# A fused eight-core transformer kernel: the first layer's attention outputs turned by DMA transposes of bf16 halves instead of by TensorE

## The chip, the cores and the metric

One Trainium2 chip runs the program on all 8 of its cores, with no traffic between them. The time of an execution is that of the slowest core, in microseconds of device time. Every core computes the first attention layer for all 16 sequences and the rest for its own two, so all cores do nearly the same work.

## What is computed

Two layers, each of gated cross-attention and a gated expert network, over 16 sequences of 56 tokens with 128 channels, and a context of 1500 rows of 128 channels for each sequence. The part that the change touches is the first attention:

```
q = _split_heads(Q @ Wq + bq, NUM_HEADS, QK_LEN)          # 16 heads of 64
k = _split_heads(K @ Wk + bk, NUM_HEADS, QK_LEN)
v = _split_heads(V @ Wv + bv, NUM_HEADS, V_LEN)
scores = jnp.einsum('bhqd,bhkd->bhqk', q, k) * scale
attn = jax.nn.softmax(scores, axis=-1)
out = jnp.einsum('bhqk,bhkd->bhqd', attn, v)
return out @ Wo + bo
```

All of it is float32 in the reference. The kernel keeps near that accuracy by splitting operands into a bf16 high half and a bf16 low half and adding three bf16 products (high by high, high by low, low by high).

## The kernel before

The key and value weights are folded away, so that queries meet the raw context rows. For each sequence (16 of them, called batches here) the 16 heads by 56 tokens give 896 rows, or seven tiles of 128: these form two **units**, an even one of four tiles (512 rows) and an odd one of three (384 rows). There are 32 units. The 1500 context rows are walked in 12 **chunks** of 125, so there are 384 chunks in all.

The order is written out by hand. Each engine has its own loop over a **step** g from -24 on, and step g takes chunk g through its last stage while other chunks are in earlier ones:

- TensorE at step g: the transposed scores of chunk g+3 (lines 521 to 523, three products, two PSUM banks in turn); the outputs of chunk g (lines 653, 654 with the high halves of the probabilities, line 657 with the low halves); one rough score product for the row maxima of the item 24 steps ahead (`scores_for_max`, line 626), which reads the next batch's `context_T`.
- VectorE: adds the negated maximum (line 1387), folds the rough scores to row maxima (1360, 1364, 1368), forms the negated maximum (1376, 1392), and makes the low halves of the next batch's context (line 1210, the helper `minus`).
- ScalarE: the exponential of chunk g+2 (line 1018), evictions of rough scores (1047), the diagonal matrices of the maxima (1057), and the normalized outputs `outputs_scaled` (1036).
- GpSimd: the low halves of the probabilities of chunk g+3 (line 489), 384 operations, and nothing else in this stage.

When a unit u has ended, at step 12(u+1), VectorE takes reciprocals, and ScalarE writes the float32 tile `outputs_scaled` [128 rows, 4 tiles, 128 channels] (semaphore `pv_out`). Three steps later TensorE turns each 128 by 128 tile through PSUM bank 6 (`transpose_outputs`, line 666, semaphore `oT`); a step on, ScalarE evicts the high half to `queries_outputs` (line 1072, `o_hi`); one more, VectorE makes the low half (line 1210, `o_lo`). The space of the unit's queries in `queries_outputs` is used again for these columns. Later "project" products (step 210 on for batches 0 to 7, step 345 on for 8 to 13, step 384 on for the last two) read them, and wait on `o_lo`.

Loads are issued by SyncE in one fixed order, all on one queue. For batch b of 1 to 15: `context_T` of b (line 360), after the scores of batch b-2 are done with that buffer (`st_mm` at 24(b-1)), which is TensorE's step 24(b-1)-4; then `context_rows` of b (line 363), after `pv_mm` at 24(b-1). Ahead of the loads of batch 10 stand two loads of 2 MB each, the first expert layer's weights `W1` and `W2` (lines 355 and 357), which nothing reads before step 384. The waits ahead of those two are long over by then:

```python
for b in range(1, NB):
    if b == 10:
        sp.wait_ge(sem("fold_lo"), 8)
        sp.wait_ge(sem("ob_mm"), 1)
        sp.dma_start(W1[:, :, :], W1_d).then_inc(sem("ld_W1"), 16)
        sp.wait_ge(sem("mbias"), 1)
        sp.dma_start(W2[:, :, :, :], W2_d).then_inc(sem("ld_W2"), 16)
    if b > 1:
        sp.wait_ge(sem("st_mm"), 2 * KC * (b - 1))
    sp.dma_start(cT_mem[:, b % 2, :], ctx_T[b]).then_inc(sem(f"ld_cT{b % 2}"), 16)
```

Of the kernel before, what the change touches and what calls it, by code (L numbers as in the profile page):

```python
# [11 lines left out]
F32 = mybir.dt.float32  # L12
BF16 = mybir.dt.bfloat16
I32 = mybir.dt.int32
ALU = mybir.AluOpType
# [110 lines left out]
def flamingo(nc, x_T, x_rows, ctx_rows, ctx_T, w_fold, small_d, mask_d, earlier_d, W1_d, W2_d, w_l1, V1_d, V2_d, out):  # L126
    stack = ExitStack()
    with stack:
        def sb(name, shape, dt=F32):
            return stack.enter_context(nc.sbuf_tensor(name, shape, dt))  # L130
# [3 lines left out]
        def sem(name):  # L134
            if name not in sems:
                sems[name] = stack.enter_context(nc.semaphore(name))
            return sems[name]
# [25 lines left out]
        qs = sb("stacked_queries", [P, STEPS1 * R1], BF16)  # L163
        xo_s = sb("own_xn_split", [P, 2, OWN], BF16)
        o_n = sb("outputs_scaled", [P, 4, C])
        diag = sb("minus_max_diagonals", [P, 4, P], BF16)
        ident = sb("ident", [P, P])
        identb = sb("ident_bf16", [P, P], BF16)
# [11 lines left out]
        U = sb("U", [P, H])  # L180
        qbias = sb("qbias", [P, H])
        prod = sb("bq_bk", [P, H])
        bq_m = sb("bq_by_head", [P, 8 * H])
        bk_m = sb("bk_by_head", [P, 8 * H])
        bias_r = sb("bias_rows", [H, 2, C])
        ob_r = sb("output_bias_row", [1, C])
        STEPS = UNITS * sum(UNIT_TILES) // 2
        rtile = sb("rtile", [STEPS, P])
# [142 lines left out]

        @block.sync
        def _(sp):
            sp.dma_start(xr[:, :, :], x_rows).then_inc(sem("ld_xr"), 16)
            sp.dma_start(work[:, 0:2048], w_fold[:, 0:2048]).then_inc(sem("ld_qk"), 16)
            sp.dma_start(small[:, :], small_d).then_inc(sem("ld_small"), 16)
# [13 lines left out]
# [11 lines that stand above are left out]
                if b > 1:  # L361
                    sp.wait_ge(sem("pv_mm"), 2 * KC * (b - 1))
                sp.dma_start(cx_float(b % 2), ctx_rows[b]).then_inc(sem(f"ld_cx{b % 2}"), 16)

            sp.wait_ge(sem("pv_mm"), CHUNKS)
            sp.dma_start(earlier, earlier_d.broadcast_to([P, TOK])).then_inc(sem("ld_earlier"), 16)

# [26 lines left out]
        def _(pool):  # L394
# [89 lines left out]
            for g in range(-M_LEAD, CHUNKS):  # L484
                s = g + S_LEAD
                if 0 <= s < CHUNKS:
                    R = unit(s // KC)[2]
                    pool.wait_ge(sem("exp_f"), s + 1)
                    pool.tensor_tensor(prob_l[:, s % 3, 0:R], prob_f[:, s % 3, 0:R], high(prob_f[:, s % 3, 0:R]),  # L489
                                       ALU.subtract).then_inc(sem("p_lo"), 1)  # L490


            pool.wait_ge(sem("p_lo"), CHUNKS)
# [38 lines left out]
        def _(pe):  # L532
# [96 lines left out]
            def spread_maxima(u):  # L629

                pe.wait_ge(sem("diag"), u + 1)
                if u:
                    pe.wait_ge(sem("mb_cp"), u)
                n = unit(u)[1]
                if u >= 2:
                    pe.wait_ge(sem("o_lo"), u - 1)
                pe.matmul(bank(MB, n * P, KP), ones_b[:, 0:KP], diag[:, 0:n, :].rearrange("p t n -> p (t n)"),
                          start=True, stop=True).then_inc(sem("mb_mm"), 1)

# [39 lines left out]
            def group(i, part, piece):  # L679

                n = GROUPS[i][1]
                if part == "project":
                    heads = GROUPS[i][3]
                    if piece == 0:
                        pe.wait_ge(sem("o_lo"), 2 * (GROUPS[i][0] + n) // NQ)
                        if i:
                            pe.wait_ge(sem("g_ez"), i)
                        else:
                            pe.wait_ge(sem("ob"), 1)
                    project(i, range(heads * piece, heads * (piece + 1)))  # L690
                if part == "mean":
                    pe.wait_ge(sem("g_x1"), i + 1)
                    pe.matmul(bank(SIDE, n), mean_w[:, :], group_of(xT, i), start=True, stop=True).then_inc(sem("g_mean"), 1)
                if part == "var":
                    pe.wait_ge(sem("g_sq"), i + 1)
                    pe.matmul(bank(SIDE, n), mean_w[:, :], group_of(sq, i), start=True, stop=True).then_inc(sem("g_var"), 1)
                if part == "router":

                    pe.wait_ge(sem("g_xn"), i + 1)
                    pe.matmul(bank(SIDE, n), Wg_rep[:, :, :].rearrange("p e j -> p (e j)"), group_of(xn, i),  # L700
                              start=True, stop=True).then_inc(sem("g_z"), 1)

            for g in range(-M_LEAD, CHUNKS + 4):
# [17 lines left out]
                        outputs(g - 1, tiles[2:])  # L721
                    outputs(g, tiles[:late])
                scores_for_max(g + M_LEAD)
                if g % KC == 3 and g >= KC:
                    transpose_outputs(g // KC - 1)
                if 0 <= g - QUERY_STEP < H:
                    fold_query(H + g - QUERY_STEP)
                if 0 <= g - FOLD_STEP < 16 and (g - FOLD_STEP) % 4 == 0:
# [16 lines left out]
                    group(i, part, piece)  # L745
                if g == CHUNKS:

                    pe.wait_ge(sem("o_lo"), UNITS - 1)
                    pe.wait_ge(sem("g_ez"), OWN_GROUP)
                    project(OWN_GROUP, range(EARLY_HEADS))  # L750

# [16 lines left out]
            pe.wait_ge(sem("w1_ready"), 1)  # L768
            for m in range(3):
                key_or_value(m)  # L770
            pe.wait_ge(sem("o_lo"), UNITS)
            project(OWN_GROUP, range(EARLY_HEADS, H))
            key_or_value(3)
            group(OWN_GROUP, "mean", 0)
# [198 lines left out]
        def _(act):  # L973
# [56 lines left out]
            def scale_outputs(u, k):  # L1030

                act.wait_ge(sem("rden"), 2 * u + k + 1)
                if u and not k:
                    act.wait_ge(sem("oT"), u)
                for i in range(2 * k, min(2 * k + 2, unit(u)[1])):
                    last = act.activation(o_n[:, i, :], pv_out(u, i), ACT.Copy, scale=rden[:, i:i + 1])  # L1036
                last.then_inc(sem("pv_out"), 1)

            for g in range(-M_LEAD, CHUNKS + 5):
# [23 lines left out]
                if (g + SPREAD) % KC == 0 and 0 <= (g + SPREAD) // KC < UNITS:  # L1063
# [1 line left out]
                    act.wait_ge(sem("mb_mm"), u + 1)  # L1065
                    R = unit(u)[2]
                    act.activation(minus_max[:, u % 2, 0:R], bank(MB, R, KP), ACT.Copy).then_inc(sem("mb_cp"), 1)
                if g % KC == 4 and g >= KC:
                    u = g // KC - 1
                    _, _, R, col, _ = unit(u)  # L1070
                    act.wait_ge(sem("oT"), u + 1)
                    act.activation(qo[:, 0, col:col + R], bank(OT, R), ACT.Copy).then_inc(sem("o_hi"), 1)
                if 0 <= g - 1 - QUERY_STEP < H:
                    query_high(H + g - 1 - QUERY_STEP)
# [118 lines left out]
        def _(dve):  # L1193
# [147 lines left out]
            for g in range(-M_LEAD, CHUNKS + 6):  # L1341
# [57 lines left out]
                    context_T_low(b + 1, CT_LOW.index(k))  # L1399
                if 0 <= b < NB - 1 and k in CX_LOW:  # L1400
                    context_rows_low(b + 1, CX_LOW.index(k))
                if g % KC == 5 and g >= KC:
                    u = g // KC - 1
                    _, _, R, col, _ = unit(u)
                    dve.wait_ge(sem("o_hi"), u + 1)
                    minus(qo[:, 1, col:col + R], bank(OT, R), qo[:, 0, col:col + R]).then_inc(sem("o_lo"), 1)
                if 0 <= g - 2 - QUERY_STEP < H:
                    query_low(H + g - 2 - QUERY_STEP)
# [253 lines left out]
```

## Time and profile before

| | |
|---|---|
| Time, median of 3 runs (lowest to highest) | 820.94 us (819.96 to 821.66) |
| Profiled execution: span of the slowest core (all cores) | 819.2 us (816.7 to 819.2) |
| TensorE matmuls | 743.5 us busy, 91% |
| VectorE | 677.3 us, 83% |
| ScalarE | 582.0 us, 71% |
| GpSimd | 453.6 us, 55% |

The span runs from the first to the last instruction of one core; the time of a run also holds what lies around it, 1.7 us here. The stage of the 384 chunks takes some 600 us of it, from about 61 to 662 us. A busy TensorE in this profile is not TensorE at its peak, since matmuls overlap; the start of one matmul to the start of the next tells what one costs.

### The profile page before, as it was taken

How to read it: one execution, taken by the hardware profiler on the slowest of the kernel's cores; microseconds unless marked ns; L12 is line 12 of the kernel's file. 1: busy time of each engine (PE TensorE's matmuls, PEld its weight loads, DVE VectorE, ACT ScalarE, POOL GpSimd, SP SyncE). 2: the span in 40 equal slices, each digit the busy share in tenths (PEclk: the TensorE clock that was granted, in tenths of full speed). 3: DMA queues.
4: the chain of work that ended last, by engine and by line, in shares of the span. 5: the costliest groups of instructions: out<-in, count | busy, mean ns of one | idle time of the engine just before them, and what ended most of it. 6: DMA issues, size and time to landing. Idle time of an engine off the chain costs nothing.

```text
span 819.2 us, 18916 instructions; the slowest of 8 cores (816.7 to 819.2 us)
## 1 busy us (share of the span) xinstructions
PE 743.5 (91%) x7155; PEld 577.6 (71%) x7155; DVE 677.3 (83%) x1434; ACT 582.0 (71%) x1248; POOL 453.6 (55%) x518
## 2 busy tenths in 40 slices
PE   5889999999989999999988999999998988359987
PEld 4337777777767777777766777777876868337877
DVE  4689897989999998999689989899887848449943
ACT  3887887788777878887666888787867576425632
POOL 4506665567656666576445667666754741316820
PEclk9999999999999999999999999999999999759998
DMA  7300202020201102072102020211100049770000
GB/s 208 123 6 2 67 11 77 2 76 3 76 7 72 48 31 77 2 199 88 72 2 76 1 77 1 77 40 39 67 12 1 2 68 144 106 186 2 2 2 4
DMA packets 9142, 44.18 MB, mean 54 GB/s; under 512 B 1332, under 2 KB 1444, under 8 KB 8284
## 3 DMA queue, kind: packets, MB, share of 16 engines
q1 hardware_dynamic: 9052, 42.97, 19.5%
q8 instruction: 57, 0.93, 0.5%
q14 instruction: 33, 0.27, 0.1%
HBM read 38.49 MB, written 1.65 MB: 49 GB/s over the span
## 4 chain that ended last, share of the span: by engine, by line
PE 54%; DVE 25%; issue 7%; DMA 6%; ACT 5%; SPq 3%; POOL 0%; DVEq 0%
PE ps L521 7%; PE ps L523 6%; PE ps L522 6%; PE ps L653 5%; PE ps L626 5%; DVE context_T_low L1210 5%; PE ps L657 5%; PE ps L654 5%; DVE work L1387 5%; DVE context_rows_low L1210 3%; PE ps L868 3%; DMA queries_outputs<-k_rows 3%; SPq L373 2%; DVE tile_score_maxima L1368 2%; DVE scores_for_maxima L1360 2%
## 5 line engine op out<-in xcount | busy, mean ns | idle before, releaser
L489 POOL TENSOR_TENSOR work<-work 125x512 bf16<-125x512 f32 (+1 forms) x384 | 377.8, 992 | 248.7 <-ACT work L1018 245.6
L1387 DVE TENSOR_TENSOR work<-ps,work 125x512 f32<-125x512 f32 (+1 forms) x384 | 235.2, 614 | 59.6 <-PE ps L523 52.7
L1018 ACT ACTIVATE work<-work 125x512 f32<-125x512 f32 (+1 forms) x384 | 218.4, 573 | 34.6 <-DVE work L1387 27.2
L653 PE MATMUL ps<-context_rows,work 125*128 125x129 bf16 x1344 | 201.6, 223 | 8.4 <-ACT outputs_scaled L1036 8.4
L654 PE MATMUL ps<-context_rows_low,work 125*128 125x129 bf16 x1344 | 199.1, 219 | 0.0
L654 PEld LDWEIGHTS ps<-context_rows_low,work 125*128 125x128 bf16 x1344 | 131.6, 98 | 33.6
L653 PEld LDWEIGHTS ps<-context_rows,work 125*128 125x128 bf16 x1344 | 130.7, 97 | 32.9 <-issue 13.0
L657 PE MATMUL ps<-context_rows,work 125*128 125x129 bf16 x1344 | 146.8, 221 | 0.3 <-POOL work L489 0.2
L626 PE MATMUL ps<-context_T,queries_outputs 128*128 128x500 bf16 x336 | 130.6, 389 | 12.6 <-ACT scores_for_maxima L1047 6.2
L521 PE MATMUL ps<-queries_outputs,context_T 128*125 128x512 bf16 (+1 forms) x384 | 136.1, 355 | 3.3 <-DVE work L1387 3.1
L523 PE MATMUL ps<-queries_outputs,context_T_low 128*125 128x512 bf16 (+1 forms) x384 | 135.7, 353 | 0.0
L522 PE MATMUL ps<-queries_outputs,context_T 128*125 128x512 bf16 (+1 forms) x384 | 135.3, 352 | 0.0
L1047 ACT ACTIVATE x_rows<-ps 128x500 bf16<-128x500 f32 x168 | 98.4, 586 | 39.8 <-PE ps L626 34.4
L1047 ACT ACTIVATE scores_for_maxima<-ps 128x500 bf16<-128x500 f32 x168 | 98.3, 585 | 39.1 <-PE ps L626 32.5
L657 PEld LDWEIGHTS ps<-context_rows,work 125*128 125x128 bf16 x1344 | 93.6, 96 | 0.8 <-POOL work L489 0.7
L522 PEld LDWEIGHTS ps<-queries_outputs,context_T 128*125 128x125 bf16 x384 | 52.8, 137 | 24.0 <-issue 1.1
L523 PEld LDWEIGHTS ps<-queries_outputs,context_T_low 128*125 128x125 bf16 x384 | 52.0, 135 | 20.2 <-issue 0.4
L516 POOL TENSOR_TENSOR work<-work 125x448 bf16<-125x448 f32 (+1 forms) x46 | 39.0, 874 | 41.0 <-ACT work L1173 41.0
L521 PEld LDWEIGHTS ps<-queries_outputs,context_T 128*125 128x125 bf16 x384 | 53.3, 139 | 9.3 <-DVE work L1387 5.5
L1210 DVE TENSOR_TENSOR context_T_low<-context_T 128x250 bf16<-128x250 f32 x90 | 58.9, 654 | 0.0
L1210 DVE TENSOR_TENSOR context_rows_low<-context_rows 125x258 bf16<-125x258 f32 x90 | 56.3, 626 | 0.0
L626 PEld LDWEIGHTS ps<-context_T,queries_outputs 128*128 128x128 bf16 x336 | 32.4, 96 | 23.9 <-ACT scores_for_maxima L1047 13.1
(289 smaller groups left out, 1108.5 us busy)
## 6 DMA issues: line engine op xcount, KB each, us to landing
context_rows<-in_ctx_rows SPq DMA_DIRECT2D x16, 755.9 KB
context_T<-in_ctx_T SPq DMA_DIRECT2D x16, 750.0 KB, 5.3
W<-in_W SPq DMA_DIRECT2D x2, 2048.0 KB, 19.0
queries_outputs<-mask_bias_and_ones SPq DMA_DIRECT2D x6, 375.0 KB
queries_outputs<-k_rows SPq DMA_DIRECT2D x6, 375.0 KB
M_N_split<-in_V SPq DMA_DIRECT2D x1, 2048.0 KB, 24.8
work<-in_w_fold SPq DMA_DIRECT2D x1, 1024.0 KB, 8.6
W<-in_w_fold SPq DMA_DIRECT2D x1, 1024.0 KB, 20.7
```

Source lines behind the costliest of these rows:

```text
L489: pool.tensor_tensor(prob_l[:, s % 3, 0:R], prob_f[:, s % 3, 0:R], high(prob_f[:, s % 3, 0:R]), ALU.subtract).then_inc(sem("p_lo"), 1)
L521: pe.matmul(dst, w(0), m(0), start=start, stop=False, skip_group_check=True)
L522: pe.matmul(dst, w(0), m(1), start=False, stop=False, skip_group_check=True)
L523: return pe.matmul(dst, w(1), m(0), start=False, stop=stop, skip_group_check=True)
L626: pe.matmul(bank(MX, BANKK), qo[:, 0, col + P * t:col + P * (t + 1)], cT_part(b % 2, 0, slice(BANKK * j, BANKK * (j + 1))), start=True, st ...
L653: pe.matmul(pv_out(u, i, CW), w, high_c, start=c == 0 and i % 2 == 0, stop=False, skip_group_check=True)
L654: pe.matmul(pv_out(u, i, CW), w, low_c, start=False, stop=False, skip_group_check=True)
L657: last = pe.matmul(pv_out(u, i, CW), prob_l[:, s % 3, P * i:P * (i + 1)], high_c, start=False, stop=c == KC - 1, skip_group_check=True)
L1018: act.activation(prob_f[:, s % 3, 0:R], shifted[:, s % 2, 0:R], ACT.Exp).then_inc(sem("exp_f"), 1)
L1047: act.activation(mxs[m // 3 % 2][:, BANKK * j:BANKK * (j + 1)], bank(MX, BANKK), ACT.Copy).then_inc(sem("mx_cp"), 1)
L1210: return dve.tensor_tensor(dst, src, hi, ALU.subtract)
L1387: dve.tensor_tensor(shifted[:, s % 2, 0:R], bank(ST + s % 2, R, KP), minus_max[:, u % 2, 0:R], ALU.add).then_inc(sem("shifted"), 1)
```

## The change

The turning of `outputs_scaled` leaves TensorE for all units but the last. GpSimd makes a bf16 high half of the tile (a copy, at step 12(u+1)+1) and a bf16 low half (a subtraction, a step later) in a new tile `outputs_scaled_split`, after its work on the probabilities of that step. SyncE issues one DMA transpose for each half straight into `queries_outputs`, between its loads: units 2b-3 and 2b-2 after the loads of batch b. The waits on `o_lo` become waits on `turned`. GpSimd's copy waits for the transposes of the unit before it, and ScalarE's next write of `outputs_scaled` waits for `o_split` instead of `oT`. The last unit keeps the way through TensorE. Three small tiles of the set-up (`bq_by_head`, `bk_by_head`, `bias_rows`) now lie in the new tile's memory; they are done with before its first use.

```diff
+        o_rows = sb("outputs_scaled_split", [P, 2, 4, C], BF16)
+        o_rows_f = o_rows[:, :, :, :].rearrange("p a t c -> p (a t c)").bitcast(F32)
...
-        bq_m = sb("bq_by_head", [P, 8 * H])
-        bk_m = sb("bk_by_head", [P, 8 * H])
-        bias_r = sb("bias_rows", [H, 2, C])
+        bq_m, bk_m = o_rows_f[:, 0:8 * H], o_rows_f[:, 8 * H:16 * H]
+        bias_r = o_rows_f[0:H, 16 * H:16 * H + 2 * C].rearrange("h (k c) -> h k c", c=C)
...
+            def turn_outputs(u):
+                _, n, R, col, _ = unit(u)
+                for a in range(2):
+                    sp.wait_ge(sem("o_split"), 2 * u + a + 1)
+                    sp.dma_start_transpose(qo[:, a, col:col + R].rearrange("p (t r) -> p t r", r=P),
+                                           o_rows[:, a, 0:n, :].rearrange("p t c -> p (t c)")).then_inc(sem("turned"), 16)
...
                 sp.dma_start(cx_float(b % 2), ctx_rows[b]).then_inc(sem(f"ld_cx{b % 2}"), 16)
+                if b > 1:
+                    turn_outputs(2 * b - 3)
+                turn_outputs(2 * b - 2)
+
+            turn_outputs(UNITS - 3)
+            turn_outputs(UNITS - 2)
...
+                if g % KC == 1 and g >= KC:
+                    u = g // KC - 1
+                    n = unit(u)[1]
+                    pool.wait_ge(sem("pv_out"), 2 * u + 2)
+                    if u:
+                        pool.wait_ge(sem("turned"), 32 * u)
+                    pool.tensor_copy(o_rows[:, 0, 0:n, :], o_n[:, 0:n, :]).then_inc(sem("o_split"), 1)
+                if g % KC == 2 and g >= KC:
+                    u = g // KC - 1
+                    n = unit(u)[1]
+                    pool.wait_ge(sem("o_split"), 2 * u + 1)
+                    pool.tensor_tensor(o_rows[:, 1, 0:n, :], o_n[:, 0:n, :], o_rows[:, 0, 0:n, :], ALU.subtract
+                                       ).then_inc(sem("o_split"), 1)
...
-                if u >= 2:
-                    pe.wait_ge(sem("o_lo"), u - 1)
...
-                        pe.wait_ge(sem("o_lo"), 2 * (GROUPS[i][0] + n) // NQ)
+                        pe.wait_ge(sem("turned"), 32 * (2 * (GROUPS[i][0] + n) // NQ))
...
-                if g % KC == 3 and g >= KC:
-                    transpose_outputs(g // KC - 1)
+                if g == CHUNKS + 3:
+                    transpose_outputs(UNITS - 1)
...
-                    pe.wait_ge(sem("o_lo"), UNITS - 1)
+                    pe.wait_ge(sem("turned"), 32 * (UNITS - 1))
...
                 if u and not k:
-                    act.wait_ge(sem("oT"), u)
+                    act.wait_ge(sem("o_split"), 2 * u)
...
-                if g % KC == 4 and g >= KC:
-                    u = g // KC - 1
+                if g == CHUNKS + 4:
+                    u = UNITS - 1
...
-                if g % KC == 5 and g >= KC:
-                    u = g // KC - 1
+                if g == CHUNKS + 5:
+                    u = UNITS - 1
```

## Rows read from the trace of the kernel before

**Rows 1.** 24 quiet steps: window, length, busy us (count) of PE, PEld, DVE, ACT, POOL; PEclk
```profile
325.29:360.84 35.55, 34.70 (x356) 27.65 (x355) 33.35 (x68) 29.36 (x63) 23.76 (x25) 1.00 0.21 60
```
**Rows 2.** Waits in those steps: engine, line, releaser; total us, times, longest
```profile
DVE work L1387 <- PE ps L523: 1.8, 3, 0.9
```
**Rows 3.** Timeline of TensorE (start us, us): four transposes and the next matmul
```profile
343.88 0.60 PE L666 MATMUL ps<-ident,outputs_scaled 128*128 128x128 f32 x4
344.31 0.33 PE L521 MATMUL ps<-queries_outputs,context_T 128*125 128x384 bf16 x1
```
**Rows 4.** Groups of instructions, whole run: count | busy us, mean ns | idle before
```profile
L489 POOL TENSOR_TENSOR work<-work 125x512 bf16<-125x512 f32 (+1 forms) x384 | 377.8, 992 | 248.7 <-ACT work L1018 245.6
L1210 DVE TENSOR_TENSOR queries_outputs<-ps,queries_outputs 128x512 bf16<-128x512 f32 (+1 forms) x32 | 19.5, 609 | 2.1 <-ACT queries_outputs L1072 2.1
L1072 ACT ACTIVATE queries_outputs<-ps 128x512 bf16<-128x512 f32 (+1 forms) x32 | 17.1, 535 | 0.7 <-PE ps L666 0.7
```
**Rows 5.** Timeline of GpSimd in the set-up: a copy from float32 to bf16
```profile
22.11 0.40 POOL L461 CAST kv_split<-L_proj_T 128x256 bf16<-128x256 f32 x1 [9.11 <-DMA L_proj_T<-in_w_l]
```
**Rows 6.** Timeline of all engines after unit 14, from the step of its transposes
```profile
344.05 0.83 POOL L489 TENSOR_TENSOR work<-work 125x384 bf16<-125x384 f32 x1 [0.42 <-ACT work L1018]
345.08 0.15 DVE L1376 TENSOR_TENSOR minus_maxima<-tile_score_maxima,rcol 128x4 f32<-128x4 f32 x1
345.15 0.83 POOL L489 TENSOR_TENSOR work<-work 125x384 bf16<-125x384 f32 x1 [0.28 <-ACT work L1018]
346.24 1.27 ACT L1057 ACTIVATE minus_max_diagonals<-ident_bf,minus_maxima 128x128 bf16<-128x128 bf16 x4
348.00 1.79 POOL L489 TENSOR_TENSOR work<-work 125x384 bf16<-125x384 f32 x2 [2.01 <-ACT work L1018]
348.88 0.35 PE L657 MATMUL ps<-context_rows,work 125*128 125x129 bf16 x3
```
**Rows 7.** Timeline of VectorE after unit 15: the same subtraction beside a GpSimd operation
```profile
362.34 0.99 DVE L1376 TENSOR_TENSOR minus_maxima<-tile_score_maxima,rcol 128x3 f32<-128x3 f32 x1
```
**Rows 8.** Timeline of SyncE's DMA issues around the loads of W1 and W2
```profile
349.97 0.33 SPq L360 DMA_DIRECT2D context_T<-in_ctx_T  x1
354.48 0.28 SPq L363 DMA_DIRECT2D context_rows<-in_ctx_rows  x1
354.89 0.33 SPq L355 DMA_DIRECT2D W<-in_W  x1
355.26 0.43 SPq L357 DMA_DIRECT2D W<-in_W  x1
386.65 0.33 SPq L360 DMA_DIRECT2D context_T<-in_ctx_T  x1
```
**Rows 9.** Line 357 (W2): issue to landing
```profile
DMA to landing us min/median/max: 21.2/21.2/21.2
```
**Rows 10.** DMA issues of the run: count, KB each, median us to landing
```profile
context_T<-in_ctx_T SPq DMA_DIRECT2D x16, 750.0 KB, 5.3
r_rows<-sq SPq DMA_DIRECT2D x1, 56.0 KB, 2.0
small<-in_small SPq DMA_DIRECT2D x1, 42.5 KB, 8.3
```
**Rows 11.** GpSimd after unit 16; TensorE at batch 9's and batch 10's first rough scores
```profile
379.60 0.83 POOL L489 TENSOR_TENSOR work<-work 125x384 bf16<-125x384 f32 x1 [0.42 <-ACT work L1018]
355.52 0.39 PE L626 MATMUL ps<-context_T,queries_outputs 128*128 128x500 bf16 x1
394.47 0.38 PE L626 MATMUL ps<-context_T,queries_outputs 128*128 128x500 bf16 x1
```
**Rows 12.** A TensorE wait early in the run, and the granted clock (PEclk) behind it
```profile
35.72 0.39 PE L626 MATMUL ps<-context_T,queries_outputs 128*128 128x500 bf16 x1 [1.93 <-ACT scores_for_maxima L1047]
36.00:38.00 2.00, 1.89 (x8) 0.56 (x7) 1.30 (x3) 1.94 (x4) 0.00 (x0) 0.73 0.36 148
38.00:40.00 2.00, 2.00 (x7) 0.81 (x6) 1.38 (x4) 1.11 (x2) 0.00 (x0) 0.50 0.32 133
```

More of the change, by code:

```diff
@@ L770, in _ @@
                 key_or_value(m)
-            pe.wait_ge(sem("o_lo"), UNITS)
+            pe.wait_ge(sem("o_lo"), 1)
             project(OWN_GROUP, range(EARLY_HEADS, H))
@@ L1067, in _ @@
                     act.activation(minus_max[:, u % 2, 0:R], bank(MB, R, KP), ACT.Copy).then_inc(sem("mb_cp"), 1)
-                if g % KC == 4 and g >= KC:
-                    u = g // KC - 1
+                if g == CHUNKS + 4:
+                    u = UNITS - 1
                     _, _, R, col, _ = unit(u)
-                    act.wait_ge(sem("oT"), u + 1)
+                    act.wait_ge(sem("oT"), 1)
                     act.activation(qo[:, 0, col:col + R], bank(OT, R), ACT.Copy).then_inc(sem("o_hi"), 1)
@@ L1401, in _ @@
                     context_rows_low(b + 1, CX_LOW.index(k))
-                if g % KC == 5 and g >= KC:
-                    u = g // KC - 1
+                if g == CHUNKS + 5:
+                    u = UNITS - 1
                     _, _, R, col, _ = unit(u)
-                    dve.wait_ge(sem("o_hi"), u + 1)
+                    dve.wait_ge(sem("o_hi"), 1)
                     minus(qo[:, 1, col:col + R], bank(OT, R), qo[:, 0, col:col + R]).then_inc(sem("o_lo"), 1)
```

## The prediction, made before the changed kernel ran

> **What bounds the kernel now.** I read the cores first: all eight spans lie within 2.5 us of one another at the same clock, so one core's trace speaks for all. Then the page's slices, where TensorE is at nine tenths or more through the whole stage of the chunks; then windows of 24 steps (one even and one odd unit), then the waits and the timeline inside one. By the spacing of the transposes in the timeline, eight of the sixteen such windows are quiet ones of 35.5 us, with nothing but the loop in them; in the others folds or projections are added, nearly all on TensorE. In a quiet window TensorE is busy 34.7 of 35.55 us at the full clock, but VectorE is close behind with 33.35 [rows 1], and almost all of its idle time is three waits for TensorE's scores, 1.8 us, early in the batch [rows 2]. For the rest of the window VectorE works off a backlog. So TensorE sets the pace with VectorE some 2 us of slack behind it, and GpSimd has 11.8 us free. The loads of context are the third thing to see: `context_T` of batch 9 is issued at 349.97 and needs 5.3 us [rows 8, 10], and TensorE's first rough score with it starts at 355.52 [rows 11]. That leaves a quarter of a us.
>
> **Removed from TensorE.** 109 transposes of 128 by 128 (all 112 but the last unit's three). Four of them push the next matmul from 343.88 to 344.31 [rows 3], 0.108 us each, although each lasts longer; 109 x 0.108 = 11.8 us. That is the most that the removal itself can give, since TensorE has so little idle time. The dropped waits on `o_lo` and `oT` ended nothing visible.
>
> **Removed from ScalarE and VectorE.** 31 evictions at 0.535 and 31 subtractions at 0.609 us [rows 4]: 16.6 and 18.9 us, both off the path. They are worth what they free VectorE of, 1.2 us in a quiet window. They stand after the two steps in which GpSimd gets its new work.
>
> **Added to GpSimd.** 31 copies and 31 subtractions. A copy of 256 columns took 0.40 us [rows 5]; 512 columns cost between that and twice it, I take 0.6. A subtraction costs what those of line 489 do, 0.83 us for three tiles and up to 1.04 for four (mean 0.99 [rows 4]). Per quiet window some 3 us, which its 11.8 us free would hide if the new operations only filled gaps. But GpSimd and VectorE get in each other's way: the tiny subtraction of line 1376 took 0.15 us beside an idle GpSimd [rows 6] and 0.99 beside a running one [rows 7]. I follow this through one even unit, in the times of [rows 6]. The copy ends near 344.25 and the operation of 344.05 after it near 345.1. VectorE's pending subtraction of context then gets in, and the new subtraction of 1.04 us runs until about 346.4, where today there is a pause. Line 1376, ended at 345.23 today, would end near 346.6. ScalarE's diagonals, 1.0 us behind it today, would start up to 1.2 us later, so would the exponentials after them, and the GpSimd operation of 348.00; TensorE takes its first result at 348.88, when it has only just ended. That chain has no slack, so an even unit could lose up to 1.2 us, where removing four transposes gives 0.43. After an odd unit line 1376 pays its 0.99 already [rows 7], so there I expect the 0.33 us of three transposes. A quiet window thus lies between 0.76 us shorter and 0.85 longer (1.2 less 0.33). I take the middle, nothing, as VectorE's 2 us of slack and the 1.2 us it is freed of work against the chain. The other 7.5 windows are TensorE's own and keep 0.76 each, 5.7 us. **Steady gain: 5.7 us**, bounds 11.8 and -1 (5.7 - 8 x 0.85).
>
> **The transposes on the queue.** 62 DMAs of 96 or 128 KB. No row shows a transposing DMA. The lower bound is a plain one: 56 KB land in 2.0 us and 750 KB in 5.3 [rows 10], which puts 128 KB at 2.3; the upper bound that I take from rows is the 5.3 us of 750 KB. I take 2.3, the nearest in size, and keep the other as a rival. For the readers 2.3 is early enough: unit 30's columns are wanted ten short steps after its split, unit 27's seven steps after, and GpSimd's wait for the unit before, behind which its probability work and then line 657 would stand, comes twelve steps later. Two pages of the Trainium skill bear on this, and no row here decides between them: "Advanced Engine Details and Errata", section "X-Bar Transpose (TRN2)", calls such transposes as fast as regular DMAs, which gives the sum that I make; "VectorE: DVE Perf Modes", section "The three transpose paths", has 1309 ns for one 128 by 128 block against 390 on TensorE, and its rules advise TensorE where PSUM will do as destination, by which a pair of four blocks each would take an estimated 10.5 us, the second rival's case.
>
> **What SyncE's queue is moved past.** This is the largest term. `turn_outputs(16)` now stands between the loads of batch 9 and the two 2 MB loads of W1 and W2. Today W1 goes out at 354.89, right behind `context_rows` at 354.48, and all is landed when `context_T` of batch 10 goes out at 386.65 [rows 8]. With the change SyncE first waits for GpSimd's second half of unit 16. The GpSimd operation before it starts at 379.60 and lasts 0.83 [rows 11]; add about 0.2 for the copy ahead of it and 1.05 for the subtraction: 381.7, and with the issue of the transpose W1 goes out near 382.1. `context_T` of batch 10 follows at 386.2, only 4 us later, behind 4 MB in one queue. That a small load waits for the large ones ahead of it is in the trace: 42.5 KB took 8.3 us behind 1.4 MB at the start, 56 KB alone 2.0 [rows 10]. What stood in the queue at 354.48, `context_rows` and W1 and W2, was landed at 355.26 + 21.2 = 376.5 [rows 8, 9], 22.0 us for 756 + 4096 KB; the new run of W1, W2 and `context_T` is as large, so it lands near 382.1 + 22.0 = 404.1. TensorE wants it at 394.47 [rows 11], less 0.43 for the transposes gone: 394.0. The engine stands for 10.1 us there, in a stretch of projections where nothing behind it can make up for that. Taking 1 us more for the transposes ahead in the queue gives 11. Then the clock: after a wait of 1.93 us that ended at 35.72 the granted clock was 0.73 and then 0.50, the 1.2 GHz level, for about 3.5 us of dense work [rows 12]; at half speed that loses some 1.8 us more. **Stall: 13 us**, bounds 10 and 16 (a transpose that holds the queue 3 us).
>
> Later loads in the list move too, and lose nothing: `context_rows` of a batch is issued ahead of the transposes, and `earlier` after the last chunk. The shared memory of the bias tiles costs nothing, as they are read before the first copy at step 13.
>
> **Sum.** Against the profiled execution: 819.2 - 5.7 + 13 = 826.5 us of span; with the 1.7 us around it (the median of 820.94 less the span) 828.2.
>
> **The rivals.**
> 1. The gain comes whole: VectorE's slack swallows GpSimd's new operations and all 11.8 us are saved. For it: VectorE is freed of 1.2 us a window. Against: its backlog, and the chain of [rows 6]. 820.9 - 11.8 + 13 = 822.1.
> 2. Transposes are slow. From the first half of unit 14 near 344.3 to `context_T` of batch 9 at 349.97 [rows 8] there are 5.7 us; past that a pair holds up the load, which has a quarter of a us to spare, and 14 loads pay each us. At 5.3 us each, 10.6 a pair: 4.9 x 14 = 69 us on top, 897; at 7 us a pair 846. Against: the size is a sixth of that of the row used.
> 3. The chain through line 1376 holds in every window, quiet or not, at 1.2 us for each of 15 even units and with odd units giving nothing: 820.9 + 18 + 13 = 852; for half of that 843.
> 4. The faster one: the stall doesn't come, because the loads share the queue so that `context_T` of batch 10 lands by 394. It decides as soon as that load passes the 4 MB ahead of it. Then 820.9 - 5.7 = 815.2, with the whole gain 809. Against: the 8.3 us of the small load.
>
> **How the numbers follow.** Forecast 0.55, on its own 823 to 833; rival 1 0.17; rival 2 0.09; rival 3 0.10; rival 4 0.09. The predicted time is the forecast's, 828.2. The range 815.5 to 845 leaves out most of rival 2, the far half of rival 3 and half of rival 4. About 0.2%, 1.6 us, is what a measurement of this kernel can tell from no change, so "slower" begins at 822.6 and "faster" ends at 819.3. The forecast (nearly all), rivals 2 and 3 and under half of rival 1 are slower: 0.80. The rest of rival 1 and the forecast's edge are the same: 0.11. Rival 4: 0.09.
>
> **What would show it.** W1 issued near 382, not 355, and one wait of line 626 for the DMA of `context_T` of some 10 us near 394, followed by a granted clock of 0.5: if that wait is missing, the queue term is wrong. Line 1376 near 1 us in even units too, and GpSimd's line 489 waiting longer for ScalarE: the chain. Quiet windows between 34.8 and 36.4 us tell the steady gain. Waits of line 626 for `context_T` in every batch: rival 2. No wait for `turned` of more than a us on any engine.

## The result and the profile after

The changed kernel takes 847.3 us (median of 4 runs, 847.2 to 855.5) against 820.5 beside it: 27 us slower by the medians, and 2.3 us above the top of the predicted range. The ratio is 1.034 (95% interval 1.030 to 1.039). In some runs cores of one die had a lower clock throughout; the times and ratios below leave such runs out, except that the run of 855.5 us, with two such cores, is in the ratio of 1.034, where the medians give 1.033.

The page of the profiled execution (847.3 us, span 845.6): busy time, share and instructions of three engines, then the chain that ended last by engine.

```profile
PE 744.6 (88%) x7046; PEld 568.5 (67%) x7046; DVE 693.5 (82%) x1403; ACT 569.1 (67%) x1217; POOL 507.5 (60%) x580
PE 36%; DVE 34%; issue 10%; DMA 8%; ACT 7%; SPq 3%; POOL 2%; DVEq 0%; ACTq 0%
```

VectorE lost 31 subtractions of 0.61 us and is busy 16 us longer all the same: its other operations became longer. The same 24 quiet steps as in [rows 1] (length; busy us of PE, PEld, DVE, ACT, POOL; clock):

```profile
324.37:361.47 37.10, 34.55 (x351) 26.73 (x349) 34.52 (x66) 28.50 (x62) 27.27 (x29) 1.00 0.18 55
```

37.10 us for 35.55. Counted from the first precise score of a batch to that of the next, the six batches from 3 on that took 35.5 us before (3, 5, 6, 7, 11 and 13) all take 37.1 to 37.2. Who waits now (total us, times, longest), one row for ScalarE and one for TensorE, and ScalarE's row of the kernel before:

```profile
ACT minus_max_diagonals L1082 <- DVE minus_maxima L1417: 38.8, 29, 2.3
PE ps L548 <- DVE work L1412: 17.6, 26, 1.9
...
ACT minus_max_diagonals L1057 <- DVE minus_maxima L1392: 8.6, 15, 1.2
```

Before, ScalarE's wait came once a batch; now it comes after nearly every unit. The timeline after an even unit answers [rows 6] (start, length, engine, line; in brackets idle time and what ended it). Lines moved: 489 is now 503, 1057 is 1082, 1376 is 1401, 657 is 682.

```profile
354.19 0.60 POOL L511 CAST outputs_scaled_split<-outputs_scaled 128x512 bf16<-128x512 f32 x1
354.76 0.82 POOL L503 TENSOR_TENSOR work<-work 125x384 bf16<-125x384 f32 x1
354.86 1.00 DVE L1235 TENSOR_TENSOR context_rows_low<-context_rows 125x258 bf16<-125x258 f32 x1
355.54 1.34 POOL L516 TENSOR_TENSOR outputs_scaled_split<-outputs_scaled,outputs_scaled_split 128x512 bf16<-128x512 f32 x1
355.79 1.12 DVE L1401 TENSOR_TENSOR minus_maxima<-tile_score_maxima,rcol 128x4 f32<-128x4 f32 x1
357.72 1.28 ACT L1082 ACTIVATE minus_max_diagonals<-ident_bf,minus_maxima 128x128 bf16<-128x128 bf16 x4 [1.21 <-DVE minus_maxima L1417]
359.49 1.79 POOL L503 TENSOR_TENSOR work<-work 125x384 bf16<-125x384 f32 x2 [1.82 <-ACT work L1043]
360.37 0.35 PE L682 MATMUL ps<-context_rows,work 125*128 125x129 bf16 x3 [0.38 <-POOL work L503]
```

The sum of four numbers in line 1401 ends with GpSimd's new subtraction, 1.12 us after it starts; the diagonals, the exponentials, GpSimd's next operation and TensorE all stand behind it in turn. After an odd unit the same thing happens one operation further up (the last row is of the kernel before):

```profile
298.86 1.09 POOL L516 TENSOR_TENSOR outputs_scaled_split<-outputs_scaled,outputs_scaled_split 128x384 bf16<-128x384 f32 x1
299.10 1.26 DVE L1385 TENSOR_TENSOR x_rows<-x_rows 128x750 bf16<-128x750 bf16 x1
299.91 1.34 POOL L503 TENSOR_TENSOR work<-work 125x512 bf16<-125x512 f32 x1
300.28 0.99 DVE L1401 TENSOR_TENSOR minus_maxima<-tile_score_maxima,rcol 128x3 f32<-128x3 f32 x1
301.92 0.43 PE L548 MATMUL ps<-queries_outputs,context_T 128*125 128x512 bf16 x1 [0.61 <-DVE work L1412]
...
290.82 0.54 DVE L1360 TENSOR_TENSOR x_rows<-x_rows 128x750 bf16<-128x750 bf16 x1
```

Line 1401 costs 0.99 here as in [rows 7], but line 1385 just ahead of it, a fold of rough scores, 0.54 us in the kernel before (line 1360 there), now takes 1.26, and so 14 times in the run. The queue of SyncE around batch 10, for [rows 8], with TensorE's wait there and the window right after it:

```profile
391.94 3.26 SPq L340 DMA_TRANSPOSE queries_outputs<-outputs_scaled_split  x2
395.31 0.50 SPq L364 DMA_DIRECT2D W<-in_W  x1
395.86 0.42 SPq L366 DMA_DIRECT2D W<-in_W  x1
399.14 0.33 SPq L369 DMA_DIRECT2D context_T<-in_ctx_T  x1
...
PE ps L653 <- DMA context_T<-in_ctx_T: 6.9, 1, 6.9
...
413.98:417.50 3.52, 3.52 (x14) 2.00 (x15) 0.48 (x1) 0.59 (x1) 0.00 (x0) 0.50 0.31 132
```

W1 goes out behind the transposes, `context_T` 3.8 us after it, and TensorE stands for 6.9 us and then runs 3.5 us at a granted clock of 0.50. The transposes themselves (count, issue min/median/max in ns; then landing):

```profile
L340 SPq DMA_TRANSPOSE queries_outputs<-outputs_scaled_split x62: 1162/1174/2169, 85.9 to 682.5; - x62
DMA to landing us min/median/max: 2.3/2.4/4.6
```

### The profile page after: what moved, and what is told of

It reads as the page before. It is cut to its first block, busy times and chain, and to the rows that moved or that the text cites. A ratio compares the mean times of both kernels' runs of the same rounds, so it can differ in the third digit from the quotient of the medians.

```text
span 845.6 us, 18759 instructions; the slowest of 8 cores (839.2 to 845.6 us)
## 1 busy us (share of the span) xinstructions
PE 744.6 (88%) x7046; PEld 568.5 (67%) x7046; DVE 693.5 (82%) x1403; ACT 569.1 (67%) x1217; POOL 507.5 (60%) x580
## 2 busy tenths in 40 slices
DMA packets 39031, 51.33 MB, mean 61 GB/s; under 512 B 31220, under 2 KB 31332, under 8 KB 38172
## 3 DMA queue, kind: packets, MB, share of 16 engines
HBM read 38.49 MB, written 1.65 MB: 47 GB/s over the span
## 4 chain that ended last, share of the span: by engine, by line
PE 36%; DVE 34%; issue 10%; DMA 8%; ACT 7%; SPq 3%; POOL 2%; DVEq 0%; ACTq 0%
DVE work L1412 7%; DVE context_T_low L1235 5%; PE ps L548 4%; DVE context_rows_low L1235 4%; PE ps L550 4%; PE ps L549 4%; PE ps L653 3%; PE ps L682 3%; DVE minus_maxima L1401 3%; DVE tile_score_maxima L1393 3%; DVE x_rows L1385 3%; PE ps L678 3%; PE ps L679 3%; PE ps L893 3%; DMA context_T<-in_ctx_T 3%
## 5 line engine op out<-in xcount | busy, mean ns | idle before, releaser
L1235 DVE TENSOR_TENSOR context_T_low<-context_T 128x250 bf16<-128x250 f32 x90 | 63.6, 707 | 0.0
L1082 ACT ACTIVATE minus_max_diagonals<-ident_bf,minus_maxima 128x128 bf16<-128x128 bf16 x112 | 36.2, 390 | 38.8 <-DVE minus_maxima L1417 38.8
```

Of the source, the lines that this page charges most:

```text
L1235: return dve.tensor_tensor(dst, src, hi, ALU.subtract)
```

## The experiments

Theory: GpSimd's two operations hold up VectorE, and through line 1401 everything behind it; and W1 stands in the way of one load. Rivals: the transposing DMAs are what costs, or GpSimd's work costs VectorE the same wherever it stands.

The last column is the ratio's distance from 1 times 821 us.

| run | us | ratio to the kernel before (95%) | us of 821 |
|---|---|---|---|
| changed kernel | 847.3 | 1.0343 (1.0300 to 1.0386) | +28.2 |
| e1 W first | 838.3 | 1.0200 (1.0163 to 1.0237) | +16.4 |
| e2 split at step 3 | 847.0 | 1.0302 (1.0281 to 1.0324) | +24.8 |
| e3 both | 834.8 | 1.0155 (1.0114 to 1.0196) | +12.7 |
| e4 GpSimd alone | 842.8 | 1.0254 (1.0221 to 1.0288) | +20.9 |
| e5 one column | 816.7 | 0.9950 (0.9933 to 0.9967) | -4.1 |
| e6 ScalarE and VectorE | 819.1 | 0.9974 (0.9963 to 0.9985) | -2.1 |
| e7 ScalarE and GpSimd | 871.0 | 1.0607 (1.0588 to 1.0626) | +49.8 |
| e8 line 1401 otherwise | 821.9 | 1.0011 (1.0001 to 1.0020) | +0.9 |
| e9 e6, odd units' line 1401 otherwise | 813.4 | 0.9899 (0.9884 to 0.9915) | -8.3 |
| e10 kernel before, same line | 816.6 | 0.9938 (0.9925 to 0.9951) | -5.1 |
| e11 kernel before, W late | 828.3 | 1.0081 (1.0062 to 1.0100) | +6.7 |

**W1 and W2 first (e1).** In the changed kernel, the two loads go out right behind `context_rows` of batch 9, ahead of the transposes.

```diff
-                if b == 10:
-                    ...
-                    sp.dma_start(W2[:, :, :, :], W2_d).then_inc(sem("ld_W2"), 16)
...
                 sp.dma_start(cx_float(b % 2), ctx_rows[b]).then_inc(sem(f"ld_cx{b % 2}"), 16)
+                if b == 9:
+                    ...
+                    sp.dma_start(W2[:, :, :, :], W2_d).then_inc(sem("ld_W2"), 16)
                 if b > 1:
                     turn_outputs(2 * b - 3)
```

> The changed kernel with one edit: the loads of W1 and W2 are issued right behind context_rows of batch 9, as before the change, ahead of the transposes of units 15 and 16. Theory of the queue: line 653's wait of 6.9 us for context_T of batch 10 goes, the window of batch 9 falls from 47.0 us to about 40 (39.0 before the change and the 1.5 us that the other windows have gained), and the time from 847 to about 840. Rival, that the whole loss is made by GpSimd's new operations and the wait is hidden work: 847, no change. The quiet windows of 37.1 us stay as they are in either case.

The time falls by 9 us by the two medians and by 12 by the ratios. The trace of the changed kernel supports the smaller figure: 6.9 us of wait and some 1.8 for 3.5 us at half the clock. No wait for `context_T` is left at batch 10. The quiet windows keep their length (row below), so most of the loss has another cause.

```profile
533.13:570.24 37.11, 34.54 (x350) 26.72 (x348) 34.51 (x66) 28.51 (x63) 27.25 (x29) 1.00 0.18 55
```

**W1 and W2 late in the kernel before (e11).** The opposite edit.

```diff
                 if b == 10:
                     ...
+                    sp.wait_ge(sem("oT"), 17)
                     sp.dma_start(W1[:, :, :], W1_d).then_inc(sem("ld_W1"), 16)
```

> The kernel before, with one wait more: the loads of W1 and W2 wait for the 17th transposed unit, so they go out about when the changed kernel sends them (near 383 us instead of 355), ahead of context_T of batch 10. Queue theory: one wait of line 626 for context_T of batch 10 of 7 to 11 us, total 828 to 832 us. Rival (the queue term needs the transposing DMAs in the queue): 820 to 822 us.

```profile
379.18 0.33 SPq L356 DMA_DIRECT2D W<-in_W  x1
385.70 0.33 SPq L361 DMA_DIRECT2D context_T<-in_ctx_T  x1
...
PE ps L627 <- DMA context_T<-in_ctx_T: 4.4, 1, 4.4
```

One wait of 4.4 us at batch 10, where 7 to 11 were expected, and 6.7 us in all: W1 went out 14.4 us before `context_T` was wanted (379.18 against the 393.5 of a batch 9 as long as before), where the changed kernel has 11.7. No transposing DMA is in this kernel: the place in the queue is enough.

**GpSimd's operations alone (e4).** The kernel before, with the copy and the subtraction added at the changed kernel's steps; nothing reads their result, TensorE still transposes, and ScalarE's next write of `outputs_scaled` waits for them as in the changed kernel.

```diff
+                if g % KC == 1 and g >= KC:
+                    ...
+                    pool.tensor_copy(o_rows[:, 0, 0:n, :], o_n[:, 0:n, :]).then_inc(sem("o_split"), 1)
+                if g % KC == 2 and g >= KC:
+                    ...
+                    pool.tensor_tensor(o_rows[:, 1, 0:n, :], o_n[:, 0:n, :], o_rows[:, 0, 0:n, :], ALU.subtract
```

> The kernel before the change with GpSimd's copy and subtraction added at the changed kernel's steps; their result is not used, TensorE still turns the outputs, and there is no DMA transpose. Theory of the chain: the quiet windows rise from 35.5 to at least 37.1 us and the time to 843 to 858, although nothing is moved on SyncE's queue. Rival, that the transposes by DMA make the loss: about 821, windows of 35.5 us.

```profile
532.95:570.14 37.19, 35.29 (x354) 27.37 (x353) 35.19 (x68) 29.46 (x64) 27.36 (x28) 1.00 0.13 43
L1389 DVE TENSOR_TENSOR minus_maxima<-tile_score_maxima,rcol x32: 101/996/1117, 50.8 to 659.5; 128x4 f32<-128x4 f32 x16, 128x3 f32<-128x3 f32 x16
```

21 us slower with no DMA added and none of TensorE's work removed: this loss needs no transposing DMA. The tiny sum has a median of 996 ns, where it was 151 in the kernel before.

**The split at another step (e2, and e3 with W first).** Both operations stand at step 3 of a unit, behind line 1401's step.

```diff
-                if g % KC == 1 and g >= KC:
+                if g % KC == 3 and g >= KC:
...
-                if g % KC == 2 and g >= KC:
+                if g % KC == 3 and g >= KC:
```

> The changed kernel with one edit: GpSimd makes both halves at step 12(u+1)+3, two steps later for the copy and one for the subtraction, in the pause of 2 us that it had there before the change. Theory of the chain (GpSimd's new operation holds up VectorE's small subtraction of line 1401, and with it the diagonals, the exponentials and TensorE): line 1401 returns to 0.15 us after even units, ScalarE's waits for it from 38.8 to about 9 us, the quiet windows go from 37.1 to 34.8 to 35.5 us, and the time from 847 to about 818 to 825. Rival, that GpSimd's work costs VectorE the same wherever it stands: windows above 36.5 us and a time above 838.

> Both edits of the two kernels before this one together. If the two causes are separate and add up: about 811 to 818, faster than the kernel before the change, with quiet windows of 34.8 to 35.5 us and no wait for context_T of batch 10. If there is a third cost of the transposes by DMA: above 821.

A miss: 847.0 and 834.8 instead of 818 to 825 and 811 to 818; e2's time is that of the rival. Line 1401 was in fact freed (median 153 ns, ScalarE's wait behind it 13.3 us instead of 38.8), and quiet windows still took 36.50. The chain of waits of e2 in such a window (start, us, what) shows where the time went:

```profile
566.68 0.83 POOL work L503
...
567.78 0.83 POOL work L503
568.60 0.96 POOL outputs_scaled_split L511
...
569.63 1.20 POOL outputs_scaled_split L516
570.83 0.79 POOL work L503
571.67 0.35 PE ps L682 x3
```

Two new operations in a row now stand ahead of line 503, on which TensorE waits. GpSimd is idle a quarter of the window, but not there.

**GpSimd's work cut to one column (e5).** With W first; from unit 1 on only one column of each tile is split, so most of what the second part reads are outputs of unit 0. The transposes by DMA stay whole.

```diff
+                    w = 1 if u else C
-                    pool.tensor_copy(o_rows[:, 0, 0:n, :], o_n[:, 0:n, :]).then_inc(sem("o_split"), 1)
+                    pool.tensor_copy(o_rows[:, 0, 0:n, 0:w], o_n[:, 0:n, 0:w]).then_inc(sem("o_split"), 1)
```

> The changed kernel with W1 and W2 loaded first, and GpSimd's two new operations cut to one column of each tile after unit 0 (so from unit 1 on the outputs that the second part reads are mostly those of unit 0; the DMA transposes stay whole). It measures what taking the transposes from TensorE, ScalarE and VectorE gives once neither W1 nor GpSimd stands in the way. Theory (GpSimd's operations cost the 17 us that are left after W1 is mended): quiet windows of 35.0 +- 0.3 us, total 809 to 815 us. Rival (the transposes had been free, because VectorE sets the pace): quiet windows of 35.5 us, 819 to 822 us. If GpSimd's work is not the cause: 837 us, as with W1 first alone.

```profile
549.97:585.23 35.26, 34.11 (x350) 26.81 (x348) 32.68 (x66) 28.49 (x63) 24.75 (x29) 1.00 0.20 58
```

GpSimd's work is the cause of the rest: 20.5 us between this run and e1. But taking the transposes away gives only 4 us, less than expected. The pitch of the steps says why: start to start of the precise scores (line 521 before, 547 to 549 in the others), median over the six quiet batches 3, 5, 6, 7, 11 and 13, for the steps that differ, counted from the batch's first. The odd unit's outputs are turned in the first half of a batch, called the odd half here, the even unit's in the second.

| step | before | changed | e5 | e8 |
|---|---|---|---|---|
| 6 (held three transposes) | 1.91 | 1.58 | 1.58 | 1.58 |
| 8 | 1.58 | 2.36 | 1.58 | 1.81 |
| 9 | 1.97 | 2.31 | 2.31 | 2.31 |
| 16 | 2.22 | 2.12 | 2.11 | 2.12 |
| 18 (held four transposes) | 1.68 | 1.25 | 1.25 | 1.25 |
| 20 | 1.02 | 1.70 | 1.02 | 1.14 |
| 21 | 1.24 | 1.30 | 1.24 | 1.65 |
| 22 | 1.48 | 2.06 | 1.74 | 1.49 |
| first 12 (odd half) | 19.08 | 19.86 | 19.08 | 19.31 |
| last 12 (even half) | 16.46 | 17.24 | 16.19 | 16.47 |
| all 24 | 35.53 | 37.11 | 35.27 | 35.79 |

At steps 6 and 18 the transposes give 0.33 and 0.44 us, exactly their pitch. Step 16 gives 0.11 more. In e5 0.34 of that is lost again at step 9 and 0.26 at step 22. At step 9 TensorE arrives earlier and waits for the same thing, line 1376's hold, as e9 below shows; step 22 isn't explained.

**Line 1401 in another form (e8).** The changed kernel with W first and GpSimd's work whole. The sum of two tensors becomes three or four operations on one tensor with a scalar for each partition.

```diff
-                    m3_done = mark(dve.tensor_tensor(m3[:, 0, 0:n], mxv[:, u % 2, 0:n], rcol[:, tile0:tile0 + n], ALU.add))
+                    for t in range(n):
+                        last = dve.tensor_scalar(m3[:, 0, t:t + 1], mxv[:, u % 2, t:t + 1], rcol[:, tile0 + t:tile0 + t + 1],
+                                                 None, ALU.add)
+                    m3_done = mark(last)
```

> The changed kernel with W1 and W2 loaded first, and line 1401 (a tiny sum of two tensors in SBUF) written as 3 or 4 operations with one tensor and a per-partition scalar each. Theory (a VectorE operation with two tensors in SBUF waits for GpSimd's running operation, one with a single tensor does not): these take some 0.06 to 0.15 us each, 0.3 to 0.6 together, instead of 1.0 to 1.1; ScalarE's diagonals wait less for minus_maxima (38 us in 29 waits so far); quiet windows fall from 37.1 to about 36 us and the total from 837 to 820 to 828 us. Rival (VectorE waits for GpSimd whatever the form, or line 1401 is not on the path): 835 to 839 us.

```profile
558.97 1.26 DVE L1384 TENSOR_TENSOR scores_for_maxima<-scores_for_maxima 128x750 bf16<-128x750 bf16 x1
560.16 0.44 DVE L1401 TENSOR_SCALAR minus_maxima<-tile_score_maxima,rcol 128x1 f32<-128x1 f32 x3
...
L1401 DVE TENSOR_SCALAR minus_maxima<-tile_score_maxima,rcol x112: 115/199/209, 50.9 to 639.0; 128x1 f32<-128x1 f32 x112
...
552.56:588.35 35.79, 34.50 (x351) 26.87 (x349) 33.38 (x71) 28.51 (x63) 27.69 (x29) 1.00 0.19 58
```

Each takes at most 0.21 us beside the same GpSimd work. The new form of this one line is worth 15.5 us (e1 less e8), but not all of that is a cost of the change: after odd units the kernel before paid the hold of line 1401 too. There the line falls from 0.99 to 0.44 us (second row), and these 0.55 are what the odd half gains on the changed kernel (19.86 to 19.31). The new hold is that after even units, 0.77 (17.24 to 16.47).

What GpSimd's work costs a quiet window, 1.84 us (changed less e5), thus has three parts by the table's halves. After odd units it is 0.78, where line 1385 (1384 here, first row) takes 1.26 us in e8 as in the changed kernel; no run frees that line alone, so this part is read from the traces. After even units line 1401 has 0.77, and 0.28 are left for GpSimd's operations ahead of line 503 (502 here), as e8's chain of waits shows:

```profile
575.42 0.93 POOL work L502
576.35 0.56 POOL outputs_scaled_split L510
576.90 0.79 POOL work L502
577.69 1.31 POOL outputs_scaled_split L515
579.00 1.18 POOL work L502
```

**The halves made by ScalarE and VectorE (e6).** In place of their old evictions, at the same steps; W first; DMA transposes kept; GpSimd as in the kernel before.

```diff
+                if g % KC == 4 and KC <= g < CHUNKS:
+                    ...
+                    act.activation(o_rows[:, 0, 0:n, :], o_n[:, 0:n, :], ACT.Copy).then_inc(sem("o_split"), 1)
...
+                if g % KC == 5 and KC <= g < CHUNKS:
+                    ...
+                    dve.tensor_tensor(o_rows[:, 1, 0:n, :], o_n[:, 0:n, :], o_rows[:, 0, 0:n, :], ALU.subtract
```

> W1 and W2 loaded first, and the halves made without GpSimd: ScalarE copies the scaled outputs to bf16 in place of its old eviction (step 12(u+1)+4), VectorE subtracts in place of its old subtraction (step +5), both in SBUF; the DMA transposes stay. Theory (only GpSimd's work hurt): as the run with one column, 809 to 816 us, faster than the kernel before. Rival (VectorE's subtraction, now with both inputs in SBUF, is held up by GpSimd's line 502 and takes 1.0 us where it took 0.61): 31 x 0.4 = 12 us back, 819 to 825 us.

819.1, 0.26% faster than the kernel before. That is the lower edge of the rival's range, but not for its reason: in the quiet window the subtraction isn't held (0.54 and 0.67 us). The theory's range had asked more of the removed transposes than e5 gives.

**ScalarE and GpSimd (e7).** As e6, but GpSimd subtracts, behind its operation of step 6.

> W1 and W2 loaded first; ScalarE makes the high half at step 12(u+1)+4, GpSimd only the low half, after its operation of step +6, away from line 1401 and one operation instead of two. Theory A (GpSimd's work costs only where line 1401, or a row of two new operations ahead of line 502, stands behind it): line 1401 at 0.15 us after even units, quiet windows of 35.0 to 35.5 us, 810 to 820 us. Theory B (any operation of GpSimd costs VectorE or the probabilities its own time, wherever it stands): half of the 17 us stay, 825 to 832 us.

Neither theory: 871.0. Line 1401 is free again (median 154 ns). Three rows, of GpSimd, SyncE and TensorE, show what is late:

```profile
380.61 1.48 POOL L508 TENSOR_TENSOR outputs_scaled_split<-outputs_scaled,outputs_scaled_split 128x512 bf16<-128x512 f32 x1
383.33 0.57 SPq L362 DMA_DIRECT2D context_T<-in_ctx_T  x1
388.40 0.40 PE L645 MATMUL ps<-context_T,queries_outputs 128*128 128x500 bf16 x1 [2.48 <-DMA context_T<-in_ctx_T]
```

The later subtraction holds the second transpose, and SyncE, which waits for it, issues the next batch's `context_T` too late. TensorE waits for it in 12 batches, 27.2 us together, about half of what e7 loses against e6; the other half wasn't taken apart. It is the mechanism of rival 2 with another cause, and it says how little room the queue has.

**The hold of the odd units taken away (e9, e10).** e6 with e8's form of the line for the units of three tiles alone, and the kernel before with that edit alone.

```diff
+                    if u % 2:
+                        for t in range(n):
+                            last = dve.tensor_scalar(...)
+                        m3_done = mark(last)
+                    else:
                         m3_done = mark(dve.tensor_tensor(...))
```

> The halves made by ScalarE and VectorE, W1 and W2 first, as in the run that took 819.2 us, and besides line 1401's sum written with one-tensor operations for the units of three tiles alone, where it already took 0.99 us beside GpSimd in the kernel before. Theory (that hold of 0.99 us stands in front of ScalarE's diagonals, or of VectorE's backlog, once a batch): three operations of 0.2 us instead, 0.4 us less in each of 15 to 16 batches, up to 6 us: 813 to 818 us. Rival (odd units lie where another chain decides): 818 to 820 us.

> The kernel before, with the same edit of its line 1376 for the units of three tiles alone: no transposing DMA, no new split. It tells whether what the run beside it gains comes from the edit or from the transposes. Theory: 815 to 820 us, and the run beside it lower by the 2 to 4 us that taking the transposes away gave. Rival: 820 to 822 us.

```profile
546.83:581.62 34.79, 34.08 (x351) 26.87 (x349) 32.82 (x70) 29.26 (x65) 24.19 (x25) 1.00 0.20 60
...
548.49:583.51 35.02, 34.50 (x357) 27.63 (x355) 32.85 (x70) 29.11 (x65) 24.20 (x25) 1.00 0.13 45
```

Both beat the kernel before, e9 by 1.0%. The edit alone gives 5 us; the transposes by DMA, with no work for GpSimd, another 3.

## Why the prediction failed, step by step

**The steady term is the step that failed**, and in it the sentence "I take the middle, nothing". A quiet window is 1.55 us longer, past even the bound of 0.85. (That bound was added up wrong: 1.2 less 0.33 is 0.87, and with the 0.43 of the even unit taken off as well it is 0.44.) Three of its parts were wrong.

- "After an odd unit line 1376 pays its 0.99 already, so there I expect the 0.33 us". I asked only whether line 1376 was already held, not what stood ahead of it. GpSimd's new subtraction holds line 1385 there, 0.72 us, and the odd half of the window grew by 0.78 (19.08 to 19.86).
- The even half grew by 0.78 us (16.46 to 17.24). The chain drawn from [rows 6] gives 1.2 less 0.43, that is 0.77. The chain was the right one and the choice threw it away, but the close number is partly luck: by e5 the half pays 1.05 for GpSimd's work and gets 0.27 for the transposes, both smaller than drawn. VectorE's "2 us of slack" are the waits of [rows 2], early in the batch; at steps 8, 9, 20 and 22 its delays reach TensorE.
- "The other 7.5 windows are TensorE's own and keep 0.76 each" was the whole 5.7 us of gain. Of the eight other batches between the first and the last, six were 0.6 to 3.1 us longer in e1 than in the kernel before, and two 0.1 and 0.6 shorter.

**The removal** was priced at 0.76 us a window, 11.8 in all. It gives 0.77 where the transposes stood, as read from [rows 3], and most of that is lost again three or four steps later; 4.1 us are left of it in e5, 3.2 between e9 and e10. "TensorE has so little idle time" was the error: TensorE was kept busy, but step 9 was already set by VectorE's held line 1376, as e9 shows by freeing it (2.30 us in e6, 1.76 in e9).

**GpSimd's two operations** cost 20.5 us (e1 less e5; 20.9 alone in e4): in a quiet window 0.78 through line 1385, 0.77 through line 1401 and 0.28 ahead of line 503. The steady term, 5.7 us of gain on record, came out as a loss of 16.4 (e1).

**The queue** was right in its mechanism and too large in its size: 13 us were priced, 9 measured by the medians, 12 by the ratios (e1). W1 went out 11.7 us before `context_T` was wanted (395.31 against the 407.0 that e1's course gives), as predicted from 382.1 and 394.0. The mis-sized term is the 22.0 us of landing: W1, W2 and `context_T` needed 18.6 (395.31 to 413.93), so the wait was 6.9 us and not 10.1. The clock behind it, 0.50 for 3.5 us, is what [rows 12] had promised.

**The transposing DMA** was sized well, 2.3 us on record and 2.4 measured. Rival 2 fell: the only long wait for `context_T` is that of batch 10. The trace agrees with the Trainium skill, "Advanced Engine Details and Errata", section "X-Bar Transpose (TRN2)", by which such transposes are as fast as regular DMAs: 2.4 us, where 2.3 was estimated from the plain loads of [rows 10]. The Trainium skill's "VectorE: DVE Perf Modes", section "The three transpose paths", gives 1309 ns a block, by which four blocks would take an estimated 5.2 us; the measured 2.4 decides.

**Rival 3** was the nearest: 843 to 852 us for a chain through line 1376, against 847.3. It had a chance of 0.10 because I weighed it against an average of slack. Its mechanism held after even units. That its 1.2 us a window come near the 1.55 measured is partly luck: the odd half, from which it expects nothing, makes half of them.

In one point of hardware all runs agree. Beside a running GpSimd operation, VectorE's sum of two small tensors in SBUF lasts up to 1.12 us instead of 0.15; the same sum on one tensor and a scalar 0.20 (e8); and line 1412, which reads PSUM and SBUF, 0.546 us for 125 x 384 in a quiet window of e4 (line 1400 there) as in the kernel before (0.545). This is what the Trainium skill has in "SBUF — State Buffer", section "Who interferes with whom": of VectorE's operations with tensor inputs in SBUF, those with two contend with a GpSimd operation that reads SBUF, through a port pair that is an exclusive lock, so that the order of issue decides who is blocked. The trace agrees: in the even unit line 1401 ends at 356.91, GpSimd's subtraction at 356.88. Applied to every two-tensor operation near the new work, not to line 1376 alone, it would have found line 1385.

What stays open: why the removal's gain is given back also at step 22 of e5, where line 1401 is free. Line 1385 freed alone wasn't tried, nor the changed kernel with line 1401's new form but W late.

## What to carry to other kernels

Slack is read at the step where the new wait falls: an engine with 2 us free in the window may have none there, and GpSimd's idle quarter was no place for 3.7 us of work. When GpSimd gets work, look at every VectorE operation with two tensors in SBUF around it, not only the one already seen to be held, and above all the tiny ones at the head of a chain; a form with one tensor and a scalar may cost less than its hold. And when an instruction is queued ahead of loads, count the time that each load had to spare: here it was a quarter of a us for `context_T` of batch 9, and some 2.5 for that of batch 10 (issued at 386.65, 5.3 us to land, wanted at 394.47).

## What I had not expected

A tiny sum, four numbers in each partition, was worth 15.5 us, 1.9% of the kernel, by its form alone (e8); part of that the kernel before was paying already, once a batch, and there the new form is worth 5 us (e10). A DMA transpose of 128 x 512 bf16 landed in 2.4 us though its packets are small (31220 under 512 bytes in the run), and e5, with all 62 of them, is faster than the kernel before; what they cost is their place in SyncE's queue, 1.17 us an issue and the wait ahead of it. Behind W1 and W2 they are late themselves: the slowest in e1 landed after 14.9 us.
